# Normalising the targets on ScalarE, and a new order for VectorE's first mask

## The chip, the cores and the metric

The kernel runs on the 8 cores of one Trainium2 chip. Every core computes 256 of the 2048 output rows and repeats the shared part for itself; there is no exchange between cores. The metric is device time in microseconds (us) of the slowest core, the median of several runs.

## The reference

Two graph layers, with a normalised input to each. What bears on this case:

```python
h = jnp.maximum(_layernorm(x), 0.0)                  # x: 2048 x 256
# layer 0: one attention over all nodes
h0 = h @ W;  s1 = h0 @ a1;  s2 = h0 @ a2
e = leaky_relu(s1[:, None] + s2[None, :], 0.2)
e = where(adj > 0, e, -9e15)
x = x + elu(softmax(e, axis=1) @ h0)
h = jnp.maximum(_layernorm(x), 0.0)
# layer 1: 8 heads, targets attend to sources
hs, ht = layer_norm(h, ln1), layer_norm(h_target, ln1)    # each masked by nodemask
q = (ht @ Wq + bq) / sqrt(32);  k = hs @ Wk + bk;  v = hs @ Wv + bv
probs = softmax(where(adj != 0, q k^T, -1e30))
ht = layer_norm(ht + masked(probs v @ Wo + bo), ln2)
x = x + ht + gelu(ht @ W1) @ W2
```

The change is about the masked `layer_norm(h_target)` of a core's own 256 target rows, and about the first 128 rows of `e`.

## The kernel before

Five engines run lists of instructions written out by hand; each waits on semaphores, and none looks ahead in its list. The 2048 nodes are 16 tiles of 128 rows. `sb` makes buffers in SBUF; `pq`, `pt` and `pa` are the three pairs of accumulator banks that TensorE writes.

**Start.** The 16 tiles of `x` are normalised, transposed by TensorE (`turn_pair`), passed through a ReLU by ScalarE (`relu_pair`), and projected two tiles at a time (`project_pair(p)`, p from 0 to 7, L443). The projection is kept as two parts: ScalarE rounds it to `proj_a` (`high_pair`, L782) and VectorE subtracts to get `proj_b` (`low_pair`, L1068). `project_pair(p)` uses the banks of pair p - 2, so it waits until `high_pair(p - 2)` and `low_pair(p - 2)` are done. `high_pair` also copies the two scores per row to `s12` (L781). TensorE spreads the second score of four tiles over the partitions (`spread_group(g)`, L414), and ScalarE copies that to a stretch of 512 of `s2_row` (`copy_row(g)`, L786, semaphore `A_row`).

**Targets.** In the middle of this, VectorE takes statistics of the two target tiles (`target_stats`, L1163 to L1168). GpSimd makes the reciprocal root and multiplies it with the node mask (`queries`, L346 and L349, semaphore `Q_root`). VectorE then subtracts the mean and multiplies (`target_normed`, L1180), scales and shifts (`target_affine`, L1172 and L1175), and TensorE transposes and projects the result to queries after its last `spread_group`.

**Edges.** For every tile t, VectorE turns the adjacency rows into a mask of 0 or 2^100 (`mask_edges(t)`, L1074), adds it to `s2_row` and keeps the least value of a row (`mask_scores(t)`, L1096). The first tile is done in three parts as `s2_row` becomes ready (`mask_first_scores(0)`, `(1)`, `(2)`, L1089): the columns 0 to 1023 need two copied rows, 1024 to 1535 three, 1536 to 2047 four, and each part takes up the least value of the one before. The last part raises `B_least`. ScalarE bends and exponentiates a tile (`bend_scores`, `bend_part`, `exponentiate_part`, L841 to L861), TensorE transposes it (`turn_weights`), ScalarE and VectorE split it in two (`high_weights` L834, `low_weights` L1103), and TensorE multiplies three products of the parts with the projections (`weigh`, L510). Behind it runs a row of small steps per tile (`join`, L1118 to L1134, then GpSimd's L369 to L375, then ScalarE's `normalise`, L875) that make keys and values. The heads' attention and the dense layers follow from about 190 us.

The adjacency tiles come over one queue of transfers, issued in a written order. Tiles 0 to 2 are issued at the start; the fourth one waits for `project_pair(7)` and for `mask_edges(0)`.

VectorE's list around the change is:

```python
low_pair(3)
target_stats()
low_pair(4)
target_normed()
target_affine()
low_pair(5)
mask_edges(0)
mask_first_scores(0)
low_pair(6)
low_pair(7)
mask_first_scores(1)
mask_first_scores(2)
```

Of the kernel before, what the change touches and what calls it, by code (L numbers as in the profile page):

```python
# [25 lines left out]
ALU = mybir.AluOpType  # L26
ACT = mybir.ActivationFunctionType
# [7 lines left out]
P = 128  # L35
# [9 lines left out]
TT = ROWS // P  # L45
# [37 lines left out]
def build(nc, x, adj, node_cols, W0, attn0, h_target, ln1_rows, ln1_cols, Wkv, Wq, Wo, late_rows, W1, W2, out):  # L83
    ctx = ExitStack()
    with ctx:
        def sb(name, shape, dt=F32, scope=ctx):
            return scope.enter_context(nc.sbuf_tensor(name, shape, dt))
# [7 lines left out]
        def sems(names):  # L95
            return [sem(n) for n in names.split()]
# [9 lines left out]
        stats, mv, rstd = sb("stats", [P, NT, 6]), sb("mv", [P, NT, 2]), sb("rstd", [P, NT])  # L106
        less_mean, att_row = sb("less_mean", [P, XG]), sb("att_row", [1, 2 * D])
        tstats, tmv, trstd = sb("tstats", [P, TT, 6]), sb("tmv", [P, TT, 2]), sb("trstd", [P, TT])
        least = sb("least", [P, 2 * QUAD, QUAD])
        recip = sb("recip", [P, TT, HEADS])  # L110
        s12 = sb("s12", [P, NT, 2])
# [44 lines left out]
        target_rows, targetT = sb("target_rows", [P, TT, D], scope=graph), sb("targetT", [P, KC, ROWS], scope=graph)  # L156
# [40 lines left out]
        Q_stats, Q_var, Q_root, Q_normed, Q_affine, Q_turned, Q_copied, Q_proj, Q_whole = sems(  # L197
            "Q_stats Q_var Q_root Q_normed Q_affine Q_turned Q_copied Q_proj Q_whole")
# [12 lines left out]
        def after(eng, s, value):  # L211

            if value > 0:
                eng.wait_ge(s, value)
# [4 lines left out]
        def tile(t):  # L219
            return 0 <= t < NT  # L220
# [106 lines left out]
        def _(pool):  # L327
# [16 lines left out]
            def queries():  # L344
                pool.wait_ge(Q_var, 1)
                pool.tensor_tensor(trstd[:], tmv[:, :, 1:2].rearrange("p k o -> p (k o)"), minus_half[:, 0:TT], ALU.pow).then_inc(Q_root, 1)  # L346
                pool.wait_ge(node_made, 1)
                pool.wait_ge(Q_root, 1)
                pool.tensor_tensor(trstd[:], trstd[:], node[:, 0:TT], ALU.mult).then_inc(Q_root, 1)  # L349

            def lift():

                pool.wait_ge(key_value_in, 32)
                pool.tensor_scalar(bq_col, bq_col, -QSCALE, None, ALU.mult).then_inc(bq_scaled, 1)
                pool.tensor_tensor(lift_col[:], ln1b_col, ln1s_col, ALU.subtract).then_inc(lift_made, 1)
                pool.wait_ge(lift_made, 1)
                pool.tensor_scalar(lift_col[:], lift_col[:], 1.0 / D, None, ALU.mult).then_inc(lift_made, 1)

            lift()
            queries()  # L360
            pool.wait_ge(A_turned, PAIRS)
            pool.wait_ge(A_proj, PAIRS)
# [414 lines left out]
        def _(act):  # L777
            def high_pair(p):
                both = pq[:, p % 2, :].rearrange("p (t d) -> p t d", d=BANK)
                act.wait_ge(A_proj, p + 1)  # L780
                act.copy(s12[:, 2 * p:2 * p + 2, :], both[:, :, D:AUG]).then_inc(A_scores, 1)  # L781
                act.copy(proj_a[:, 2 * p:2 * p + 2, :], both[:, :, 0:D]).then_inc(A_high, 1)  # L782

            def copy_row(g):
                act.wait_ge(A_spread, g + 1)
                act.copy(s2_row[:, g * BANK:(g + 1) * BANK], pa[:, g % 2, :]).then_inc(A_row, 1)  # L786


            def relu_pair(p):
                act.wait_ge(A_turned, p + 1)  # L790
                act.activation(hT[:, :, p * 2 * P:(p + 1) * 2 * P], pt[:, p % 2, :].rearrange("p (c n) -> p c n", c=KC), ACT.Relu).then_inc(A_hT, 1)

            def relu_group(g):
                relu_pair(2 * g)
                relu_pair(2 * g + 1)
# [10 lines left out]

            normalise_group(0)
            relu_pair(0)
            normalise_group(1)
            relu_pair(1)  # L810
# [6 lines left out]
            copy_row(0)  # L817
            high_pair(4)
            relu_group(3)
            high_pair(5)  # L820
            copy_row(1)
            high_pair(6)
# [208 lines left out]
        def _(dve):  # L1031
# [32 lines left out]
            def low_pair(p):  # L1064

                both = pq[:, p % 2, :].rearrange("p (t d) -> p t d", d=BANK)
                dve.wait_ge(A_high, p + 1)
                dve.tensor_tensor(proj_b[:, 2 * p:2 * p + 2, :], both[:, :, 0:D], proj_a[:, 2 * p:2 * p + 2, :].bitcast(F32), ALU.subtract).then_inc(A_low, 1)  # L1068

            def mask_edges(t):  # L1070
                if tile(t):
                    dve.wait_ge(adj_loaded[t], 16)
                    after(dve, B_least, t - 1)
                    dve.tensor_scalar(edge_mask[:, t % 2, :], adj_in[:, t % ADJ_SLOTS, :], 0, MASKED, ALU.is_le, ALU.mult).then_inc(B_mask, 1)  # L1074
# [6 lines left out]
            def mask_first_scores(piece):  # L1081

                first, end, rows = ((0, 2 * BANK, 2), (2 * BANK, 3 * BANK, 3), (3 * BANK, 4 * BANK, 4))[piece]
                at = slice(first, end)
                dve.wait_ge(B_mask, 1)
                dve.wait_ge(A_row, rows)
                if piece:
                    dve.wait_ge(B_first, piece)
                dve.tensor_tensor_reduce(edge[:, 0, at], s2_row[:, at], edge_mask[:, 0, at], 1.0, first_least[:, piece - 1:piece] if piece else HIGHEST, ALU.add, ALU.min,  # L1089
                                         first_least[:, piece:piece + 1] if piece < 2 else edge_least[:, 0:1]).then_inc(B_least if piece == 2 else B_first, 1)  # L1090
# [69 lines left out]
            def target_stats():  # L1160
                dve.wait_ge(target_in, 32)
                for t in range(TT):
                    dve.bn_stats(tstats[:, t, :], target_rows[:, t, :]).then_inc(Q_stats, 1)  # L1163
                for t in range(TT):
                    dve.wait_ge(Q_stats, t + 1)
                    dve.bn_aggr(tmv[:, t, :], tstats[:, t, :]).then_inc(Q_stats, 1)
                dve.wait_ge(Q_stats, 2 * TT)
                dve.tensor_scalar(tmv[:, :, 1:2], tmv[:, :, 1:2], EPS, None, ALU.add).then_inc(Q_var, 1)  # L1168

            def target_affine():  # L1170
                dve.wait_ge(Q_normed, TT)
                dve.tensor_tensor(target_rows[:], target_rows[:], ln1s.rearrange("p (o d) -> p o d", o=1).broadcast_to([P, TT, D]), ALU.mult).then_inc(Q_affine, 1)  # L1172
                dve.wait_ge(Q_affine, 1)
                for t in range(TT):
                    dve.scalar_tensor_tensor(out=targets[:, t, :], in0=ln1b, scalar=node[:, t:t + 1], in1=target_rows[:, t, :], op0=ALU.mult, op1=ALU.add).then_inc(Q_affine, 1)  # L1175

            def target_normed():
                dve.wait_ge(Q_root, 2)
                for t in range(TT):
                    dve.tensor_scalar(target_rows[:, t, :], target_rows[:, t, :], tmv[:, t, 0:1], trstd[:, t:t + 1], ALU.subtract, ALU.mult).then_inc(Q_normed, 1)  # L1180

            def mask_and_least(n, heads=range(QUAD)):
                if 0 <= n < ROUNDS:
# [83 lines left out]
            x_normed(4)  # L1267
            low_pair(3)
            target_stats()
            low_pair(4)  # L1270
            target_normed()
            target_affine()
            low_pair(5)
            mask_edges(0)
            mask_first_scores(0)
            low_pair(6)
            low_pair(7)
            mask_first_scores(1)
            mask_first_scores(2)

            mask_edges(1)
# [125 lines left out]
```

## Time and profile before

| | |
|---|---|
| median of 3 runs | 295.49 us (295.1 to 295.51) |
| the profiled execution's own time | 295.49 us |
| its span, first to last instruction, slowest core (core 7) | 293.6 us |
| spans of the eight cores | 291.0 to 293.6 us |
| TensorE busy | 280.0 us, 95% |
| VectorE busy | 239.9 us, 82% |
| ScalarE busy | 216.5 us, 74% |
| GpSimd busy | 72.6 us, 25% |

In the profile PE is TensorE's multiplications, DVE is VectorE, ACT is ScalarE, POOL is GpSimd. Times in timelines count from the first instruction of the core's span. Instructions that follow each other on an engine overlap by about a tenth of a microsecond, so the start of the next one tells more than start plus duration. About 1.9 us of the time lie around the span.

### The profile page before, as it was taken

To read this page: it belongs to the slowest core of one execution; us is meant where nothing else is said; L and a number is where in the kernel's file an instruction comes from. 1 tells how busy PE (TensorE), PEld (TensorE's weight loads), DVE (VectorE), ACT (ScalarE), POOL (GpSimd) and SP (SyncE) were. 2 spreads that over 40 slices of the span, in tenths; PEclk is the share of its full clock that TensorE was granted. 3 is DMA by queue.
4 is the path that set the end of the run, shared out by engine and by line. 5 is a ranking of instruction groups with operands and counts; after the bars stand their busy time and mean duration, and the time that the engine had idled before them with its cause. 6 is when DMAs were issued, how large, how long until landed. Compare 5 with 4: busy or idle time off the path is not lost.

```text
span 293.6 us, 6460 instructions; the slowest of 8 cores (291.0 to 293.6 us)
## 1 busy us (share of the span) xinstructions
PE 280.0 (95%) x2446; PEld 239.7 (82%) x2446; DVE 239.9 (82%) x529; ACT 216.5 (74%) x359; POOL 72.6 (25%) x111
## 2 busy tenths in 40 slices
PE   7899988999999999999999999999999999899886
PEld 6588868899999999999999999756666666577676
DVE  1988999999999899898998867688888888945532
ACT  3255699898988899888998883429778788698441
POOL 2222000442123311233123331060199900002020
PEclk9799999999999999999999999999999999999999
DMA  6898394870442344313440000001700000000001
GB/s 174 233 319 278 125 279 165 230 199 27 164 144 65 118 161 161 144 42 142 161 161 2 0 2 2 1 0 57 233 1 3 2 2 0 2 2 3 1 0 38
DMA packets 7649, 28.22 MB, mean 96 GB/s; under 512 B 1089, under 2 KB 3649, under 8 KB 5058
## 3 DMA queue, kind: packets, MB, share of 16 engines
q1 hardware_dynamic: 7618, 27.80, 30.0%
q8 instruction: 20, 0.33, 0.4%
q14 instruction: 11, 0.09, 0.1%
HBM read 27.54 MB, written 0.26 MB: 95 GB/s over the span
## 4 chain that ended last, share of the span: by engine, by line
PE 74%; DVE 15%; issue 5%; ACT 3%; POOL 2%; DVEq 0%; POOLq 0%; ACTq 0%
PE pa L510 27%; PE pt L414 10%; PE pq L414 8%; PE pq L599 6%; PE pa L614 5%; PE pt L542 4%; PE pt L556 3%; PE pa L562 3%; PE pa L730 2%; PE pq L443 2%; DVE ring L1193 2%; DVE edge_mask L1074 2%; DVE edge L1096 2%; PE pq L710 1%; PE pa L580 1%
## 5 line engine op out<-in xcount | busy, mean ns | idle before, releaser
L510 PE MATMUL pa<-proj_a,weight_a 128*128 128x256 f32 x256 | 74.9, 293 | 1.0 <-DVE weight_b L1103 0.7
L510 PE MATMUL pa<-proj_a,weight_b 128*128 128x256 f32 x256 | 72.4, 283 | 0.0
L510 PE MATMUL pa<-proj_b,weight_a 128*128 128x256 f32 x256 | 72.3, 283 | 0.0
L510 PEld LDWEIGHTS pa<-proj_a,weight_a 128*128 128x128 f32 x256 | 48.7, 190 | 3.3 <-issue 3.2
L510 PEld LDWEIGHTS pa<-proj_b,weight_a 128*128 128x128 f32 x256 | 48.8, 191 | 0.0
L510 PEld LDWEIGHTS pa<-proj_a,weight_b 128*128 128x128 f32 x256 | 48.7, 190 | 0.0
L1103 DVE TENSOR_TENSOR weight_b<-pq,weight_a 128x1024 fp32r<-128x1024 f32 x32 | 39.1, 1223 | 6.0 <-ACT weight_a L834 5.7
L973 ACT ACTIVATE ring<-ring,least 128x1024 f32<-128x1024 f32 x32 | 37.0, 1157 | 7.3 <-DVE least L1193 7.3
L369 POOL TENSOR_TENSOR brstd<-own_var,minus_half 128x1 f32<-128x1 f32 x16 | 8.8, 550 | 120.0 <-DVE own_var L1134 120.0
L1193 DVE CUSTOM_DVE_ANT_0 ring<-pq,mask,least 128x512 f32<-128x512 f32 x48 | 33.8, 746 | 4.1 <-PE pq L599 4.1
L414 PE MATMUL pq<-ident,edge 128*128 128x128 f32 x256 | 33.4, 273 | 2.5 <-ACT edge L855 1.4
L414 PE MATMUL pt<-ident,ring 128*128 128x128 f32 x256 | 35.0, 279 | 0.8 <-ACT probs L980 0.3
L834 ACT CAST weight_a<-pq 128x1024 fp32r<-128x1024 f32 x32 | 32.5, 1014 | 2.5 <-PE pq L414 2.1
L1096 DVE CUSTOM_DVE_ANT_0 edge<-s_row,edge_mask 128x2048 f32<-128x2048 f32 x15 | 34.2, 2282 | 0.0
L414 PEld LDWEIGHTS pt<-ident,ring 128*128 128x128 f32 x256 | 28.4, 144 | 5.6 <-issue 3.9
L414 PEld LDWEIGHTS pq<-ident,edge 128*128 128x128 f32 x256 | 28.6, 140 | 3.7 <-ACT edge L855 2.2
L1201 DVE COPY probs<-pt 128x512 f32<-128x512 f32 x32 | 22.0, 689 | 10.4 <-PE pt L414 9.8
L861 ACT ACTIVATE edge<-edge,less_max 128x2048 f32<-128x2048 f32 x15 | 30.3, 2022 | 0.0
L843 ACT ACTIVATE edge<-edge,s 128x2048 f32<-128x2048 f32 x15 | 29.9, 1996 | 0.0
L614 PEld LDWEIGHTS pa<-probs,value 128*32 128x32 f32 x512 | 12.0, 109 | 11.9 <-issue 8.8
L980 ACT COPY probs<-pt 128x512 f32<-128x512 f32 x32 | 18.8, 588 | 3.4 <-PE pt L414 3.3
L599 PE MATMUL pq<-keyT,queryT 32*128 32x512 f32 x128 | 20.3, 639 | 0.5 <-issue 0.2
(179 smaller groups left out, 521.9 us busy)
## 6 DMA issues: line engine op xcount, KB each, us to landing
adj_in<-in_adj SPq DMA_DIRECT2D x18, 1024.0 KB, 6.3
x_tile<-in_x SPq DMA_DIRECT2D x16, 128.0 KB, 2.7
w<-in_W SPq DMA_DIRECT2D x2, 1024.0 KB, 8.2
x_in_rows<-in_x SPq DMA_DIRECT2D x3, 512.0 KB, 8.3
x_in_rows<-in_x SPq DMA_DIRECT2D x2, 256.0 KB, 4.3
key_value<-in_Wkv SPq DMA_DIRECT2D x1, 512.0 KB, 10.5
last_rows<-in_late_rows SPq DMA_DIRECT2D x1, 512.0 KB, 6.1
w<-in_W SPq DMA_DIRECT2D x1, 256.0 KB, 6.1
```

What stands on the lines that cost most here:

```text
L414: return pe.transpose(dst, src, ident[:])
L510: last = pe.matmul(pa[:, t % 2, 0:D], weights[:, h, k * P:(k + 1) * P], rows[:, j, :], start=(j == 0 and i == 0), stop=(j == NT - 1 and i ...
L599: pe.matmul(score_bank(i), queryT[here, m, t * P:(t + 1) * P], keyT[here, m, r * BANK:(r + 1) * BANK], start=True, stop=True).then_inc(C_q ...
L614: last = pe.matmul(pa[at:at + HD, u % 2, 0:P], value[:, c * BLK + k, u % HEADS, :], probs[:, c, k * P:(k + 1) * P], start=(c == 0), stop=( ...
L834: act.copy(weight_a[:, h, :], pq[:, h, :]).then_inc(B_a, 1)
L843: act.activation(here, here, ACT.Prelu, **bent_by).then_inc(B_leaky, 1)
L861: act.activation(here, here, ACT.Exp, bias=less_max[:, t:t + 1], scale=-1.0, accum_out=total[:, t:t + 1]).then_inc(B_exp, 1)
L973: act.activation(here, here, ACT.Exp, bias=least[:, u % (2 * QUAD), QUAD - 1:QUAD], scale=-1.0, accum_out=sums[:, u, half:half + 1]).then_ ...
L1096: dve.tensor_tensor_reduce(edge[:, t % SLOTS, :], s2_row[:], edge_mask[:, t % 2, :], 1.0, HIGHEST, ALU.add, ALU.min, edge_least[:, t:t + 1 ...
L1103: dve.tensor_tensor(weight_b[:, h, :], pq[:, h, :], weight_a[:, h, :].bitcast(F32), ALU.subtract).then_inc(B_b, 1)
L1193: dve.tensor_tensor_reduce(ring[:, slot, at], score_bank(i), mask[:, u // HEADS, at], 1.0, least[:, slot, r - 1:r] if r else HIGHEST, ALU. ...
L1201: dve.tensor_copy(probs[:, c, :], pt[:, c % 2, :]).then_inc(C_odd, 1)
```

## The change

- `target_normed` is taken out of VectorE. In its place ScalarE runs `normalise_targets` between `relu_group(3)` and `high_pair(5)`: two passes of scale and shift. The shift is the negative mean times the reciprocal root: VectorE writes the negative mean to the new `less_tmean` in `target_stats`, and GpSimd multiplies it, after its two instructions for `trstd`. ScalarE waits for that third one.
- `mask_edges(0)` moves up on VectorE, from behind `low_pair(5)` to the place of `target_normed`, ahead of `target_affine`.
- `mask_first_scores(1)` moves up, from behind `low_pair(7)` to directly behind `mask_first_scores(0)`.

```diff
+        less_tmean = sb("less_tmean", [P, TT])
...
                 pool.tensor_tensor(trstd[:], trstd[:], node[:, 0:TT], ALU.mult).then_inc(Q_root, 1)
+                pool.wait_ge(Q_root, 2)
+                pool.tensor_tensor(less_tmean[:], less_tmean[:], trstd[:], ALU.mult).then_inc(Q_root, 1)
...
+            def normalise_targets():
+                act.wait_ge(Q_root, 3)
+                for t in range(TT):
+                    act.activation(target_rows[:, t, :], target_rows[:, t, :], ACT.Identity, bias=less_tmean[:, t:t + 1], scale=trstd[:, t:t + 1]).then_inc(Q_normed, 1)
+
...
             relu_group(3)
+            normalise_targets()
             high_pair(5)
...
                 dve.wait_ge(Q_stats, 2 * TT)
+                dve.tensor_scalar(less_tmean[:], tmv[:, :, 0:1].rearrange("p k o -> p (k o)"), -1.0, None, ALU.mult)
                 dve.tensor_scalar(tmv[:, :, 1:2], tmv[:, :, 1:2], EPS, None, ALU.add).then_inc(Q_var, 1)
...
-            def target_normed():
-                dve.wait_ge(Q_root, 2)
-                for t in range(TT):
-                    dve.tensor_scalar(target_rows[:, t, :], target_rows[:, t, :], tmv[:, t, 0:1], trstd[:, t:t + 1], ALU.subtract, ALU.mult).then_inc(Q_normed, 1)
...
             low_pair(4)
-            target_normed()
+            mask_edges(0)
             target_affine()
             low_pair(5)
-            mask_edges(0)
             mask_first_scores(0)
+            mask_first_scores(1)
             low_pair(6)
             low_pair(7)
-            mask_first_scores(1)
             mask_first_scores(2)
```

## Rows read from the trace of the kernel before

**Rows 1.** The head of the page.

```profile
span 293.6 us, 6460 instructions; the slowest of 8 cores (291.0 to 293.6 us)
```

**Rows 2.** Busy time by stretch, core 7: its length, PE, PEld, DVE, ACT, POOL, PEclk, DMA, GB/s.

```profile
35.00:42.00 7.00, 5.59 (x33) 4.37 (x33) 7.00 (x8) 6.83 (x10) 0.00 (x0) 1.00 0.90 263
42.00:64.00 22.00, 20.15 (x165) 19.17 (x165) 21.46 (x37) 20.64 (x26) 4.78 (x8) 1.00 0.67 202
64.00:190.00 126.00, 125.55 (x1059) 123.15 (x1058) 111.34 (x212) 103.95 (x145) 30.05 (x53) 1.00 0.27 92
```

**Rows 3.** Timeline of VectorE, core 7: start, duration, engine, line, operation, idle before.

```profile
25.44 0.69 DVE L1068 TENSOR_TENSOR proj_b<-pq,proj_a 128x512 fp32r<-128x512 f32 x1
26.52 0.73 DVE L1180 TENSOR_SCALAR target_rows<-target_rows,tmv,trstd 128x256 f32<-128x256 f32 x2 [0.39 <-POOL trstd L349]
27.29 0.69 DVE L1172 TENSOR_TENSOR target_rows<-target_rows,affine_rows 128x512 f32<-128x512 f32 x1
...
28.82 0.68 DVE L1068 TENSOR_TENSOR proj_b<-pq,proj_a 128x512 fp32r<-128x512 f32 x1
29.42 1.22 DVE L1074 TENSOR_SCALAR edge_mask<-adj_in 128x2048 bf16<-128x2048 int32 x1
30.67 1.22 DVE L1089 CUSTOM_DVE_ANT_0 edge<-s_row,edge_mask 128x1024 f32<-128x1024 f32 x1
...
33.95 0.75 DVE L1089 CUSTOM_DVE_ANT_0 edge<-s_row,edge_mask,first_least 128x512 f32<-128x512 f32 x1 [0.17 <-DVE first_least L1089]
```

**Rows 4.** Timeline of TensorE, core 7: the last projection, the first transposes of edges.

```profile
29.79 1.91 PE L443 MATMUL pq<-w,hT 128*128 128x258 f32 x8
...
37.41 1.09 PE L414 MATMUL pq<-ident,edge 128*128 128x128 f32 x8 [0.48 <-ACT edge L855]
```

**Rows 5.** Timelines of VectorE, TensorE and ScalarE on core 2.

```profile
28.03 0.68 DVE L1068 TENSOR_TENSOR proj_b<-pq,proj_a 128x512 fp32r<-128x512 f32 x1
...
28.86 1.98 PE L443 MATMUL pq<-w,hT 128*128 128x258 f32 x8 [0.99 <-DVE proj_b L1068]
...
31.79 0.58 ACT L786 COPY s_row<-pa 128x512 f32<-128x512 f32 x1 [0.25 <-PE pa L414]
```

**Rows 6.** Transfer of adjacency tile 0, core 7: its issue, microseconds until it landed.

```profile
L278 SPq DMA_DIRECT2D adj_in<-in_adj x1: 583/583/583, 7.2 to 7.2; - x1
...
DMA to landing us min/median/max: 13.6/13.6/13.6
```

**Rows 7.** Timeline of VectorE, core 7: two small instructions in a row.

```profile
4.62 0.17 DVE L1046 TENSOR_SCALAR less_mean<-mv 128x2 f32<-128x2 f32 x1
4.69 0.16 DVE L1047 TENSOR_SCALAR mv<-mv 128x2 f32<-128x2 f32 x1
```

**Rows 8.** Chain of waits, core 7: start, microseconds, what.

```profile
9.98 1.09 ACT x_in_rows L805 x2
```

**Rows 9.** Timeline of GpSimd, core 7: the targets' reciprocal root and its product.

```profile
25.43 0.72 POOL L346 TENSOR_TENSOR trstd<-tmv,minus_half 128x2 f32<-128x2 f32 x1 [2.02 <-DVE tmv L1168]
26.29 0.20 POOL L349 TENSOR_TENSOR trstd<-trstd,node 128x2 f32<-128x2 f32 x1
```

**Rows 10.** GpSimd's L373 (min/median/max ns); GpSimd and VectorE timelines around 63 and 72 us.

```profile
L373 POOL TENSOR_SCALAR less_bmean<-bmv,brstd x16: 264/1332/2384, 54.8 to 192.2; 128x1 f32<-128x1 f32 x16
...
63.21 0.27 POOL L373 TENSOR_SCALAR less_bmean<-bmv,brstd 128x1 f32<-128x1 f32 x1
63.40 2.28 DVE L1096 CUSTOM_DVE_ANT_0 edge<-s_row,edge_mask 128x2048 f32<-128x2048 f32 x1
...
72.42 1.33 POOL L373 TENSOR_SCALAR less_bmean<-bmv,brstd 128x1 f32<-128x1 f32 x1
72.48 1.22 DVE L1074 TENSOR_SCALAR edge_mask<-adj_in 128x2048 bf16<-128x2048 int32 x1
73.83 0.19 POOL L375 TENSOR_TENSOR less_bmean<-less_bmean,node 128x1 f32<-128x1 f32 x1
```

**Rows 11.** Timeline of ScalarE, core 7: the last copied row.

```profile
32.64 0.59 ACT L786 COPY s_row<-pa 128x512 f32<-128x512 f32 x1 [0.25 <-PE pa L414]
```

## The prediction

> **What bounds the kernel now.** I read the page first, then the chain of waits, then busy time by stretch, then the four engines' timelines from 24 to 42 us side by side, and last every GpSimd instruction that was long for its kind. The page says TensorE and looks like the whole answer; the last instruction comes 293.6 us after the first [rows 1]. By stretch it is less simple [rows 2]: from 64 to 190 us TensorE has no gap to speak of (125.55 of 126 us), but from 35 to 42 us VectorE is busy 7.00 of 7.00 us and TensorE 5.59, and from 42 to 64 us VectorE has 21.46 of 22. So whatever moves VectorE's first large pass after 34.6 us moves the moment at which TensorE's dense stretch begins, and with it the end. A microsecond there is a microsecond of the total; there is no idle VectorE time between 34.6 and 50 us in which it could get lost.
>
> What VectorE does before 34.6 us is in [rows 3]. `low_pair(4)` starts at 25.44, `target_normed` waits 0.39 us for GpSimd and starts at 26.52, `target_affine` at 27.29, `low_pair(5)` at 28.82, `mask_edges(0)` at 29.42, then the three parts of the first tile, the last one at 33.95. That start, 33.95, is the figure that I follow. TensorE is close behind: `project_pair(7)` needs `low_pair(5)` and starts at 29.79, only 0.29 us after it [rows 3, 4]; it had no idle time before it, so the two are nearly tied. Core 2 shows the tie broken: there `low_pair(5)` runs from 28.03 to 28.71, TensorE sits idle 0.99 us and starts the pair at 28.86, 0.15 after, and the last `copy_row` of ScalarE begins 2.93 us after that and takes 0.58 [rows 5]. The last part of the first tile needs that `copy_row(3)`. So in the new order a late `low_pair(5)` comes back to VectorE by way of TensorE and ScalarE.
>
> **The change, part by part.** Removed from VectorE: `target_normed`, 26.52 to 27.29, 0.77 us. Its 0.39 us wait ahead goes too, since `mask_edges(0)` needs only its adjacency tile, issued at 7.2 us and landed 13.6 us later, 20.8 us [rows 6], over 5 us early. The reordering alone would also fold `mask_first_scores(1)` in ahead of `low_pair(6)`. It needs three copied rows instead of two, and two ends bound the cost: nothing, if ScalarE is done, or a wait.
>
> Added: one small VectorE instruction, 0.07 us from start to start [rows 7]; one GpSimd product; two ScalarE passes of 128x256, 1.09 us for a pair of this shape [rows 8]; and the handovers between them, about 0.03 each (26.29 plus 0.20 to 26.52, [rows 3, 9]). Against it the work taken from VectorE was 0.77 us. The path from variance to normalised rows becomes longer, and `target_affine` stands on it, with `low_pair(5)` queued behind it on VectorE.
>
> Now the part that I weigh most. GpSimd's power runs from 25.43 for 0.72, its product starts 0.14 later [rows 9]. With the added instruction this is 25.50 to 26.22, and 26.36. `mask_edges(0)` now starts 0.60 after `low_pair(4)`, as it did after `low_pair(5)` [rows 3]: 26.04, to 27.26. So the products fall inside it. What the trace shows of that pair [rows 10]: the same small GpSimd line L373, 0.27 us at 63.21, has a median of 1.33 over its 16; at 72.42 it takes 1.33 and ends at 73.75, and VectorE's mask pass runs from 72.48 to 73.70. From 72 to 174 us it repeats whenever the pass comes right behind. GpSimd stands still until 0.05 us after the mask pass has ended. The bounds for the first product are therefore 0.20 us, if it is spared, and until 27.31, if it is held. I take held: it starts 0.32 us into a pass, as clearly inside as any row.
>
> The Trainium skill ("SBUF — State Buffer", section "SBUF: two separate sides") calls the port pair that VectorE and GpSimd share an exclusive lock, which the one that starts first keeps for its whole instruction. The trace agrees on the blocking, not on who wins: at 72.42 GpSimd started 0.06 earlier and was the one held. By that rule the mask pass would wait for the power's end at 26.22, 0.18 later than I take it, and the total be 0.18 longer.
>
> The working, for core 7, the slowest: the first product ends 27.31; the second starts 0.08 later and takes 0.19 [rows 10], 27.58. ScalarE from 27.61 for 1.09, 28.70. `target_affine` at 28.73, where before it was 27.29: 1.44 late, with VectorE idle about 1.5 us after the mask pass. From it to `low_pair(5)` are 1.53 [rows 3]: 30.26, ending 0.68 later at 30.94. `project_pair(7)` at 31.09, instead of 29.79. The last `copy_row` starts 2.93 later and takes 0.58 [rows 5]: 34.60. The last part of the tile starts at 34.63, instead of 33.95: **0.68 us late**.
>
> VectorE's own work gives an earlier time, so it isn't the bound: `mask_first_scores(0)` at 30.86, the second part 1.39 later (the pass of 1.22, and 0.17 until the running minimum is there, [rows 3]) at 32.25, and both low pairs behind it, each 0.6 and the second waiting for ScalarE's rounding: near 34.4.
>
> **What is queued behind the new waits.** On ScalarE `normalise_targets` waits for GpSimd until 27.6 and holds `high_pair(5)` and `copy_row(1)` until 28.6; both are done near 29.8. Their users come later: the spread directly ahead of `project_pair(7)` needs only the small copy, near 28.8, and that pair stood at 29.79 before and stands at 31.09 now; `low_pair(5)` is at 30.26, the first part at 30.86. Cost nothing, with under 1 us to spare; without this cover it would be the 1.09 us of the two passes. On GpSimd what follows waits for the last projection anyway. On the DMA queue the fourth adjacency tile waits for the last projection too and is issued about 1.4 us later; between that and its mask VectorE has over ten microseconds of other passes, of which the full stretch from 35 to 42 us is a part [rows 2], so it stays hidden. TensorE reaches the first transposes of edges 1.37 late by its own queue (1.30, and 0.07 for a pair started from rest, [rows 4, 5]), and the 0.48 idle ahead of them takes up a part: 0.89 late. ScalarE's first weights follow that; VectorE has two masks and a full pass to do before it wants them, so I count its own 0.68, and keep the other 0.21 for the range.
>
> Sum against the profiled execution's own time: 293.6 + 0.68 of span and the 1.9 around it is 296.2, and as the profiled time, 295.49, is also the median of the runs, the median should be 295.49 + 0.68 = 296.2, 0.23% more. About 0.2%, or 0.59 us, is what can be told from no change here.
>
> **The rivals.**
> (a) The power is caught too. It has 0.18 us left when the mask pass starts. For being spared: at 63.21 a GpSimd instruction with 0.08 left got through [rows 10]. For being caught: 0.18 is more than that. If its write waits until 27.31, the products end at 27.92 instead of 27.58: shift 1.02, 296.5. If instead VectorE waits for it, 0.86, 296.35.
> (b) The products are not held. Then they end at 26.83, ScalarE at 27.95, `target_affine` at 27.98, 0.69 late; the last part at 33.88, 0.07 early: 295.4, no change. The gain in VectorE's work is then eaten by the tie between `low_pair(5)` and `project_pair(7)`. Against it stand the 1.33 rows.
> (c) Faster. The last `copy_row` ended at 33.23 [rows 11]; if it stayed there the last part would start at 33.26, and VectorE has its other work done by then (33.95 less the 0.39 wait and the 0.77 of `target_normed` is 32.8): 0.69 early, 294.8. It decides when `low_pair(5)` ends by 29.64, that is when ScalarE has normalised both tiles by 27.40. Even unheld I get 27.95, so the two ScalarE passes would have to cost half of their rows.
> (d) The delay is partly swallowed between 42 and 64 us, where TensorE or ScalarE and not VectorE end some wait: 0.3 late, 295.8. For it: the chain wanders over all four engines there. Against it: VectorE's 21.46 of 22.
> (e) TensorE's rest of 1.3 us before the last projection makes its granted clock fall to 1.2 GHz. Against it: core 2 rested 0.99 and its pair took 1.98 against 1.91 without a rest [rows 4, 5]. At half the clock the pair would take up to twice as long: about 2 us more, 298.
>
> **How the numbers follow.** Forecast 45%, (a) 18%, (b) 18%, (c) 8%, (d) 6%, (e) 5%. The forecast's 0.68 is close to the bound of 0.59, and the runs of before spread over 0.4 us, so I count two thirds of it as slower, all of (a) and (e) but a little: 0.53 slower; the rest of it, (b) and (d): 0.38 no change; (c) and a little of (b): 0.09 faster. The range leaves out (c), (e) and the far edges: from 295.2, just under (b), to 296.8, above (a).
>
> **What would show it.** In the changed kernel: the mask pass at about 26.0 and GpSimd's product of `trstd` long, over 0.9 us, ending within 0.1 of the pass; VectorE idle about 1.5 us before `target_affine`, released by ScalarE's `target_rows`; `project_pair(7)` with over 1 us idle before it, released by VectorE's `proj_b`; the last part of the tile started by ScalarE's `s_row`, 0.7 late against the start of the projections. A product of 0.2 us makes it (b). A last part at or before 33.9, with the pair not waiting, makes it (c) and me wrong. A power of over 1.5 us makes it (a).

## The result, and the profile after

The changed kernel is slower: 296.54 us against 295.38, ratio 1.0036, 95% interval 1.0025 to 1.0048. The medians are 1.16 us apart, and by the ratio it is 1.06; the forecast was 0.68, and rival (a), in which GpSimd's power is caught too, gave 1.02. Some executions fall into a slower state of the chip (here one of the eight before, at 325.92 us, and two of the eight after, at 310.54 and 315.95); medians are of all executions, ratios and their intervals of the others alone. The profiled span is 294.7 us (core 1), against 293.6 [rows 1].

GpSimd's timeline after, the same stretch as [rows 9]: start, duration, engine, line, operation, idle before.

```profile
25.49 1.77 POOL L347 TENSOR_TENSOR trstd<-tmv,minus_half 128x2 f32<-128x2 f32 x1 [0.93 <-DVE tmv L1178]
27.40 0.20 POOL L350 TENSOR_TENSOR trstd<-trstd,node 128x2 f32<-128x2 f32 x1
27.67 0.19 POOL L352 TENSOR_TENSOR less_tmean<-less_tmean,trstd 128x2 f32<-128x2 f32 x1
```

The power of 2 elements per partition takes 1.77 us where it took 0.72, and ends at 27.26. VectorE's timeline after, to be held against [rows 3], says what ends there:

```profile
25.24 0.16 DVE L1178 TENSOR_SCALAR tmv<-tmv 128x2 f32<-128x2 f32 x1
25.39 0.69 DVE L1077 TENSOR_TENSOR proj_b<-pq,proj_a 128x512 fp32r<-128x512 f32 x1
26.00 1.22 DVE L1083 TENSOR_SCALAR edge_mask<-adj_in 128x2048 bf16<-128x2048 int32 x1
29.02 0.69 DVE L1182 TENSOR_TENSOR target_rows<-target_rows,affine_rows 128x512 f32<-128x512 f32 x1 [1.81 <-ACT target_rows L795]
...
30.55 0.68 DVE L1077 TENSOR_TENSOR proj_b<-pq,proj_a 128x512 fp32r<-128x512 f32 x1
31.15 1.22 DVE L1098 CUSTOM_DVE_ANT_0 edge<-s_row,edge_mask 128x1024 f32<-128x1024 f32 x1
...
35.02 0.75 DVE L1098 CUSTOM_DVE_ANT_0 edge<-s_row,edge_mask,first_least 128x512 f32<-128x512 f32 x1 [0.24 <-ACT s_row L789]
```

The mask pass runs from 26.00 to 27.22, at its usual 1.22 us; the power ends 0.04 behind it. The mask fills what was a wait of 0.39 us and opens one of 1.81. The last part of the first tile is started by ScalarE's `s_row`, at 35.02 instead of 33.95.

TensorE and ScalarE after, against [rows 4, 5] and [rows 11]:

```profile
31.38 1.98 PE L446 MATMUL pq<-w,hT 128*128 128x258 f32 x8 [1.47 <-DVE proj_b L1077]
...
38.47 1.09 PE L417 MATMUL pq<-ident,edge 128*128 128x128 f32 x8
```
```profile
27.90 1.09 ACT L795 ACTIVATE target_rows<-target_rows,less_tmean,trstd 128x256 f32<-128x256 f32 x2 [1.55 <-POOL less_tmean L352]
...
34.30 0.59 ACT L789 COPY s_row<-pa 128x512 f32<-128x512 f32 x1 [0.25 <-PE pa L417]
```

`project_pair(7)` starts 1.59 us later than it did and had 1.47 us of idle ahead. ScalarE waited 1.55 us for GpSimd before its two passes. The first transposes of edges now have no idle ahead, 38.47 against 37.41.

How the loss goes on from there needs no story. From the start of the last part to the end of the span were 259.65 us before (293.6 - 33.95) and are 259.68 after. In the kernels below that leave the rest as it is this distance lies between 259.5 and 259.8. So the time of every one can be read from that one start, and to be rid of differences between cores in the first 24 us I count it from the start of `low_pair(4)`: 8.51 us before, 9.63 after. I call this the **stretch**. That GpSimd is **held** means here that one of its instructions lasts until a pass of VectorE has ended.

### The profile page after: what moved, and what is told of

Read it like the earlier page. It is cut to its first block, busy times and chain, and to the rows that moved or that the text cites. A ratio compares the mean times of both kernels' runs of the same rounds, so it can differ in the third digit from the quotient of the medians.

```text
span 294.7 us, 6462 instructions; the slowest of 8 cores (292.5 to 294.7 us)
## 1 busy us (share of the span) xinstructions
PE 280.0 (95%) x2446; PEld 239.6 (81%) x2446; DVE 239.4 (81%) x528; ACT 217.2 (74%) x361; POOL 73.7 (25%) x112
## 4 chain that ended last, share of the span: by engine, by line
PE 70%; DVE 15%; issue 5%; DMA 3%; ACT 3%; POOL 3%; SPq 1%; DVEq 0%; ACTq 0%; POOLq 0%
PE pa L513 27%; PE pt L417 9%; PE pq L417 8%; PE pq L602 6%; PE pa L617 5%; PE pt L545 4%; PE pt L559 3%; DMA x_in_rows<-in_x 3%; PE pa L733 2%; DVE ring L1198 2%; DVE edge L1105 2%; PE pq L713 1%; DVE stats L1045 1%; DVE x_in_rows L1061 1%; PE pa L583 1%
```

## The experiments

Theory H: the mask pass holds GpSimd still; `target_affine` waits for GpSimd and ScalarE, and `low_pair(5)` and `project_pair(7)` wait behind it. Theory R: the way over GpSimd's third instruction and ScalarE is longer by itself, wherever the mask stands. Each was timed beside the kernel before, on the same chip as it. e1, e2, e6, e7 and e11 are edits of the changed kernel, and so is e5; e3, e4 and e8 are edits of the kernel before; e9 is e5 with one more edit, and e10 is e8 with the same one.

| kernel | stretch, us | power, us | median, us (before) | ratio (95%) |
|---|---|---|---|---|
| before | 8.51 | 0.72 | 295.38 | 1 |
| changed | 9.63 | 1.77 | 296.54 (295.38) | 1.0036 (1.0025 to 1.0048) |
| e1_mask_back | 9.22 | 0.73 | 295.99 (295.40) | 1.0019 (1.0010 to 1.0028) |
| e2_mask_waits | 8.56 | 0.73 | 295.34 (295.40) | 0.9998 (0.9989 to 1.0006) |
| e3_mask_only | 9.27 | 0.73, product 1.02 | 296.22 (295.40) | 1.0033 (1.0020 to 1.0047) |
| e4_parts_only | 8.52 | 0.72 | 295.33 (295.40) | 0.9994 (0.9985 to 1.0003) |
| e5_pair_first | 7.92 | 1.80 | 294.78 (295.47) | 0.9970 (0.9951 to 0.9989) |
| e6_mask_pieces | 8.88 | 0.78 to 1.01 | 295.81 (295.47) | 1.0020 (1.0006 to 1.0034) |
| e7_mask_odd | 9.63 | 1.81 | 296.57 (295.47) | 1.0037 (1.0023 to 1.0051) |
| e8_pair_first_vector | 7.92 | 0.73, product 1.02 | 294.85 (295.47) | 0.9977 (0.9968 to 0.9986) |
| e9_two_masks | 8.76 | 1.79 | 295.29 (295.38) | 0.9990 (0.9965 to 1.0015) |
| e10_two_masks_vector | 10.93 | 0.73 | 296.06 (295.38) | 1.0031 (1.0019 to 1.0043) |
| e11_mean_after | 10.82 | 0.72 to 1.75 | 296.48 (295.38) | 1.0043 (1.0030 to 1.0056) |

Stretch and power are of the slowest core of the profile; where a range stands for the power, it is of all cores. e8's are of its core 0, since another core with the same span, 292.8 us, got its node column late (the transfer that GpSimd's list waits for ahead of these instructions). In the profiles of e10 and e11 the slowest core is one that began `low_pair(4)` early and then waited for a transfer, so their stretches are long by that too.

### e1: the mask back in its place

```diff
 low_pair(4)
-mask_edges(0)
 target_affine()
 low_pair(5)
+mask_edges(0)
 mask_first_scores(0)
```

> The changed kernel with mask_edges(0) put back behind low_pair(5); ScalarE still normalises. The distance from the start of low_pair(4) to the start of the last part of the first tile was 8.51 us before and 9.63 after. Theory H (the mask pass on VectorE holds GpSimd's power until it ends, and all that waits for GpSimd is late): the power is back at 0.72 us, low_pair(5) ends near 30.2 on the clock of the kernel before, project_pair(7) starts 0.5 late, and VectorE's own list, with the mask behind the late pair, gives a distance of 9.15: about 296.0 us, ratio 1.002. Theory R (the longer way over three GpSimd steps and ScalarE alone makes it slow, wherever the mask is): distance 9.6 or more, no better than the changed kernel, 296.5.

Stretch 9.22 (9.15 expected under H), 295.99 us. The power is 0.73, `target_affine` starts 2.56 us behind `low_pair(4)`, where in the changed kernel it was 3.63. So of the 3.63 about 1.07 is the hold. What e1 still loses, 0.71 us of stretch, is the longer way itself: before, `target_affine` started 1.85 behind `low_pair(4)`, and here VectorE waits 1.87 us for ScalarE with nothing in the gap.

### e2: the mask kept clear of GpSimd

```diff
 low_pair(4)
+dve.wait_ge(Q_root, 3)
 mask_edges(0)
```

> The changed kernel, in which VectorE waits for GpSimd's third target instruction before it starts mask_edges(0), so that the two never overlap. This delays the mask by 0.8 us on purpose. H: the power takes 0.72, the products 0.2 each, the mask runs beside ScalarE's two passes, target_affine starts near 28.1 instead of 29.0, distance about 8.6, 295.5 us, ratio 1.000 to 1.001: a later mask makes the kernel faster than the changed one. R: the mask is only later, nothing gets faster: 296.5 or more.

One added wait, in which VectorE does nothing for 0.74 us, and the kernel is about 1.1 us faster than the changed one (ratios 0.9998 and 1.0036) and equal to the one before. VectorE and GpSimd of this kernel:

```profile
25.43 0.69 DVE L1077 TENSOR_TENSOR proj_b<-pq,proj_a 128x512 fp32r<-128x512 f32 x1
26.86 1.23 DVE L1083 TENSOR_SCALAR edge_mask<-adj_in 128x2048 bf16<-128x2048 int32 x1 [0.74 <-POOL less_tmean L352]
28.00 0.69 DVE L1182 TENSOR_TENSOR target_rows<-target_rows,affine_rows 128x512 f32<-128x512 f32 x1
...
33.99 0.75 DVE L1098 CUSTOM_DVE_ANT_0 edge<-s_row,edge_mask,first_least 128x512 f32<-128x512 f32 x1 [0.24 <-ACT s_row L789]
```
```profile
25.49 0.73 POOL L347 TENSOR_TENSOR trstd<-tmv,minus_half 128x2 f32<-128x2 f32 x1 [2.08 <-DVE tmv L1178]
26.36 0.19 POOL L350 TENSOR_TENSOR trstd<-trstd,node 128x2 f32<-128x2 f32 x1
26.63 0.20 POOL L352 TENSOR_TENSOR less_tmean<-less_tmean,trstd 128x2 f32<-128x2 f32 x1
```

R falls here as the cause of the loss: the way over ScalarE is the same as in the changed kernel, and the loss is gone. What R is worth is e1's 0.71 us, when nothing fills the time; here the mask fills it. These rows are also rival (b) of the prediction acted out, though with one more wait: unheld, the last part is 0.05 us from where it was before, and the 0.77 us taken from VectorE bring nothing.

### e3: the early mask alone

```diff
 low_pair(4)
+mask_edges(0)
 target_normed()
 target_affine()
 low_pair(5)
-mask_edges(0)
 mask_first_scores(0)
```

> The kernel before with one edit, mask_edges(0) moved up between low_pair(4) and target_normed; VectorE still normalises. H: the power is 1.7 to 1.8 us, trstd is ready at 27.6 instead of 26.5, target_normed starts 1.1 late, low_pair(5) too, distance near 9.5, 296.4 us, ratio 1.003: the mask alone makes the whole loss, without ScalarE. R: the mask fills VectorE's 0.39 us wait, distance 8.1 to 8.5, 295.1 to 295.4.

Slower by 0.33%, with VectorE normalising as before; most of the change's loss is in this one move. But on the three slowest cores (5, 6 and 7) the hold came at another place than I had expected. Core 5:

```profile
25.12 0.73 POOL L346 TENSOR_TENSOR trstd<-tmv,minus_half 128x2 f32<-128x2 f32 x1 [2.01 <-DVE tmv L1168]
25.99 1.02 POOL L349 TENSOR_TENSOR trstd<-trstd,node 128x2 f32<-128x2 f32 x1
```
```profile
25.13 0.69 DVE L1068 TENSOR_TENSOR proj_b<-pq,proj_a 128x512 fp32r<-128x512 f32 x1
25.74 1.22 DVE L1074 TENSOR_SCALAR edge_mask<-adj_in 128x2048 bf16<-128x2048 int32 x1
27.04 0.73 DVE L1180 TENSOR_SCALAR target_rows<-target_rows,tmv,trstd 128x256 f32<-128x256 f32 x2
```

The power had 0.11 us left when the pass started and ran through; the product behind it started inside the pass and took 1.02 instead of 0.20, to 27.01, 0.05 behind the pass. That is the case of the forecast. The stretch is 9.27 where I had said 9.5. On the other five cores it went as expected, in the same execution: the power was held, and the stretch is 9.58 or 9.59. Core 4:

```profile
24.41 1.68 POOL L346 TENSOR_TENSOR trstd<-tmv,minus_half 128x2 f32<-128x2 f32 x1 [2.01 <-DVE tmv L1168]
```
```profile
24.84 1.22 DVE L1074 TENSOR_SCALAR edge_mask<-adj_in 128x2048 bf16<-128x2048 int32 x1
```

The power had 0.29 us left there when the pass started.

### e4: the two parts in a row alone

```diff
 mask_first_scores(0)
+mask_first_scores(1)
 low_pair(6)
 low_pair(7)
-mask_first_scores(1)
 mask_first_scores(2)
```

> The kernel before with one edit, mask_first_scores(1) moved up behind mask_first_scores(0). Both theories: 8.50, no change, 295.4 us; the 0.17 us turn round for the running minimum stands between the first two parts instead of between the last two. A rival, that the pair in a row delays low_pair(6) and with it TensorE, would give 0.3 us or more.

8.52, 295.33 us, no change, as expected: the 0.17 us for the running minimum only changes its place.

### e5: the last projection taken out from behind the targets

```diff
 # ScalarE
-normalise_targets()
 high_pair(5)
 copy_row(1)
+normalise_targets()
...
 # VectorE
 mask_edges(0)
-target_affine()
 low_pair(5)
 mask_first_scores(0)
+target_affine()
 mask_first_scores(1)
```

> The changed kernel, with low_pair(5) taken out from behind the targets. ScalarE does high_pair(5) and copy_row(1) ahead of normalise_targets; VectorE's list is low_pair(4), mask_edges(0), low_pair(5), mask_first_scores(0), target_affine, mask_first_scores(1), low_pair(6), low_pair(7), mask_first_scores(2). Nothing is done about GpSimd, so its power is held as long as in the changed kernel. H with the second half of the prediction (the hold costs only because low_pair(5), and with it project_pair(7), stood behind it): low_pair(5) near 28.1, project_pair(7) on time at 29.8, the last part at 33.3, distance 7.9 against 8.51 before and 9.63 after: 0.7 us faster than before, 294.8, ratio 0.998. R (ScalarE's way itself costs): distance 8.5 or more, 295.4 or slower. A third, that the gain is lost to TensorE's own list before the first transposes of edges: distance 7.9, but the time only 0.3 to 0.5 us better.

Faster than both, 0.3% against the kernel before (interval 0.1% to 0.5%). The hold is all there, and costs nothing:

```profile
25.69 1.80 POOL L347 TENSOR_TENSOR trstd<-tmv,minus_half 128x2 f32<-128x2 f32 x1 [2.08 <-DVE tmv L1178]
```
```profile
28.25 0.69 DVE L1077 TENSOR_TENSOR proj_b<-pq,proj_a 128x512 fp32r<-128x512 f32 x1 [0.79 <-ACT proj_a L785]
...
30.01 0.69 DVE L1182 TENSOR_TENSOR target_rows<-target_rows,affine_rows 128x512 f32<-128x512 f32 x1
...
33.55 0.75 DVE L1098 CUSTOM_DVE_ANT_0 edge<-s_row,edge_mask,first_least 128x512 f32<-128x512 f32 x1
```
```profile
29.99 1.91 PE L446 MATMUL pq<-w,hT 128*128 128x258 f32 x8
...
37.00 1.09 PE L417 MATMUL pq<-ident,edge 128*128 128x128 f32 x8
```

`low_pair(5)` waits for ScalarE's rounding and nothing else, `project_pair(7)` has no idle ahead of it, and the stretch is 7.92. The 0.69 us of rival (c) are there once `low_pair(5)` is in time: 0.59 in the stretch, 0.69 between the medians, 0.89 by the ratio.

### e6: the mask in four pieces

```diff
-dve.tensor_scalar(edge_mask[:, t % 2, :], adj_in[:, t % ADJ_SLOTS, :], 0, MASKED, ALU.is_le, ALU.mult).then_inc(B_mask, 1)
+pieces = 4 if t == 0 else 1
+for k in range(pieces):
+    at = slice(k * N // pieces, (k + 1) * N // pieces)
+    done = dve.tensor_scalar(edge_mask[:, t % 2, at], adj_in[:, t % ADJ_SLOTS, at], 0, MASKED, ALU.is_le, ALU.mult)
+done.then_inc(B_mask, 1)
```

> The changed kernel with mask_edges(0) written as four instructions of 512 columns in place of one of 2048. If GpSimd is held for as long as one VectorE instruction runs, it gets in between two of them: the power ends by about 26.5 (1.0 us instead of 1.77) and each product waits at most for the end of a piece, so that the chain ends near 27.2 instead of 27.9; target_affine starts 0.6 earlier than in the changed kernel, distance near 9.0, 295.9 us. If VectorE keeps GpSimd out as long as it has such instructions in a row, the power stays at 1.8 and nothing is gained: distance 9.7, 296.6.

Core 3 of this kernel, whose node column came in time:

```profile
25.45 0.88 POOL L347 TENSOR_TENSOR trstd<-tmv,minus_half 128x2 f32<-128x2 f32 x1 [2.09 <-DVE tmv L1182]
26.48 0.21 POOL L350 TENSOR_TENSOR trstd<-trstd,node 128x2 f32<-128x2 f32 x1
26.76 0.26 POOL L352 TENSOR_TENSOR less_tmean<-less_tmean,trstd 128x2 f32<-128x2 f32 x1
```
```profile
25.88 1.42 DVE L1086 TENSOR_SCALAR edge_mask<-adj_in 128x512 bf16<-128x512 int32 x4
28.18 0.69 DVE L1186 TENSOR_TENSOR target_rows<-target_rows,affine_rows 128x512 f32<-128x512 f32 x1 [0.88 <-ACT target_rows L795]
```

The same columns in four instructions cost VectorE 0.20 us more, and all three GpSimd instructions get in between the pieces: 0.88, 0.21, 0.26. The hold lasts as long as one instruction. 295.81 us, as expected (295.9). Of the 1.12 us that the change adds to the stretch 0.75 are gone; in time it is 0.34 us behind the kernel before by the medians and 0.59 by the ratio. It stays behind e2 since the three instructions need 1.57 us from start to end, against 1.34 there: the stretch of this core is 8.89, and that of e2's core 0, where the power also starts 0.17 behind `low_pair(4)`, 8.67.

### e7: the mask with an odd number of columns

```diff
-dve.tensor_scalar(edge_mask[:, t % 2, :], ...).then_inc(B_mask, 1)
+for at in (slice(0, N - 1), slice(N - 1, N)) if t == 0 else (slice(0, N),):
+    done = dve.tensor_scalar(edge_mask[:, t % 2, at], ...)
+done.then_inc(B_mask, 1)
```

> The changed kernel with mask_edges(0) as 2047 columns and then 1, the same values. The Trainium skill (Advanced Engine Details and Errata, VectorE Performance Modes) ties the fast mode over two ports to outer sizes that are both even or both odd and equal, so by the page this pass may or may not stay fast. By the measured passes: if it stays at about 1.2 us, the power is held as before, distance 9.7. If it becomes slow, about 2.2 us by the elements of mask_scores (2.28 for the same columns), and GpSimd is held by any long VectorE pass, the power ends near 28.3 and the distance is about 10.6. If it becomes slow and only the fast form holds GpSimd, the power is 0.73, the products 0.2, target_affine starts when the pass ends near 28.3 instead of 29.0, and the distance is about 8.9 in spite of the slower mask.

The pass stayed fast, 1.28 us for both instructions, so this one doesn't tell what it was made for. The power was 1.81, the stretch 9.63, all as in the changed kernel. Whether a mask at half the speed would leave GpSimd alone stays open. That only a fast pass holds it is ruled out by the kernel before: `mask_scores` takes 2.28 us for as many columns, and on core 7 L373, 0.27 us when it is left alone, lasts until 0.05 us behind it.

```profile
54.80 2.38 POOL L373 TENSOR_SCALAR less_bmean<-bmv,brstd 128x1 f32<-128x1 f32 x1
57.27 0.19 POOL L375 TENSOR_TENSOR less_bmean<-less_bmean,node 128x1 f32<-128x1 f32 x1
```
```profile
54.85 2.28 DVE L1096 CUSTOM_DVE_ANT_0 edge<-s_row,edge_mask 128x2048 f32<-128x2048 f32 x1
57.05 1.22 DVE L1103 TENSOR_TENSOR weight_b<-pq,weight_a 128x1024 fp32r<-128x1024 f32 x1
```

Nor does every long pass hold it: L375 stands inside `low_weights` (L1103, 57.05 to 58.27), which reads one of its inputs from the accumulator banks, and takes its usual 0.19.

### e8: the order of e5, with VectorE normalising

```diff
 low_pair(4)
-target_normed()
-target_affine()
+mask_edges(0)
+target_normed()
 low_pair(5)
-mask_edges(0)
 mask_first_scores(0)
+target_affine()
+mask_first_scores(1)
 low_pair(6)
 low_pair(7)
-mask_first_scores(1)
 mask_first_scores(2)
```

> The kernel before, all normalising on VectorE, with its list reordered: low_pair(4), mask_edges(0), target_normed, low_pair(5), mask_first_scores(0), target_affine, mask_first_scores(1), low_pair(6), low_pair(7), mask_first_scores(2). GpSimd's product is held by the mask as in e3_mask_only, but target_normed starts right behind the mask anyway, and low_pair(5) follows at 28.1, when ScalarE has its half. Then the last part waits for copy_row(3) alone: distance 7.9, the same as expected of e5_pair_first: 294.8 us, ratio 0.998. That would say that the order is what matters and not the engine that normalises. If this one is slower than e5_pair_first by 0.3 us or more, VectorE's 0.77 us counts after all.

7.92 and 294.85 us, the same as e5. On cores 0, 2 and 5 the hold falls on the product (1.01 to 1.02), on 4, 6 and 7 on the power (1.68); the stretch is 7.91 to 7.92 on the first three and 8.01 on the others. On core 0 `target_normed` starts right behind the mask, and `low_pair(5)` is in time. ScalarE's help was worth nothing there: in e5 VectorE stands idle for those 0.8 us.

### e9 and e10: the second mask moved up too

```diff
 mask_edges(0)
+mask_edges(1)
...
 mask_first_scores(2)
-mask_edges(1)
 mask_edges(2)
```

> e5_pair_first with mask_edges(1) moved up too, directly behind mask_edges(0), into the 0.79 us in which VectorE waits there for ScalarE. The second mask takes 1.14 off VectorE's list behind the first tile and delays low_pair(5) by 0.35, to 28.6, still ahead of what project_pair(7) at 29.9 needs. GpSimd is held by both masks in turn, its last product ends near 28.9 instead of 28.1, ScalarE normalises 0.3 later, and nobody waits for that. The last part starts 8.1 behind low_pair(4), 0.2 later than in e5_pair_first, and VectorE's first mask_scores 0.9 earlier. If VectorE's list alone sets the time behind it: 0.9 us faster than e5_pair_first, 293.9, ratio 0.995. If ScalarE's and TensorE's first steps on tile 0 set it, which are not earlier: 294.8 as e5_pair_first or 0.2 worse.

> The same move of mask_edges(1) in e8_pair_first_vector, where VectorE normalises. Its list has no gap there, so target_normed (0.77) comes behind both masks, low_pair(5) near 29.3 instead of 28.1, project_pair(7) about 0.2 late, and the last part 8.7 behind low_pair(4): 0.8 later, with 1.14 saved behind it. 294.5 us, between e8_pair_first_vector and e9_two_masks. The difference to e9_two_masks, 0.6, is what ScalarE's taking over is worth, if anything.

Both kernels have this edit. Both times missed: 295.29 and 296.06 us. On some cores, the slowest among them, the second adjacency tile hadn't landed; VectorE of e9 and then of e10, each on its slowest core:

```profile
27.56 1.23 DVE L1083 TENSOR_SCALAR edge_mask<-adj_in 128x2048 bf16<-128x2048 int32 x1 [0.60 <-DMA adj_in<-in_adj]
```
```profile
27.88 1.23 DVE L1074 TENSOR_SCALAR edge_mask<-adj_in 128x2048 bf16<-128x2048 int32 x1 [2.12 <-DMA adj_in<-in_adj]
```

In e10 `low_pair(5)` stood behind that, and TensorE idled 2.18 us before its last projection. In e9 the last part was 0.84 us later than in e5 (8.76 against 7.92). The pass of 1.14 us that was taken away behind it shortened the rest by 0.35 only, from 259.65 to 259.30; the span is that of e5, 293.2, because this core began `low_pair(4)` 0.49 us earlier than e5's. The transfer isn't the whole reason, then. On cores 3, 5, 6 and 7 of e9 the tile had landed, and there the stretch is 8.00, against 7.70 on the cores of e5 that began alike (the power 0.17 or 0.18 behind `low_pair(4)`), and the rest 0.3 shorter: nothing gained. The first transposes of edges start 3.44 us behind the last part in e9 and 3.45 in e5; that way, over ScalarE and TensorE, doesn't pass through the mask that was moved, as the second branch of the expectation has it.

What ScalarE's help is worth under a full VectorE list can be read from cores on which both masks ran without a wait. Core 3 of e10 has a stretch of 8.72, the 8.7 expected, and core 0 of e9 8.01; core 0 of e10 has 8.89 and core 3 of e9 8.00. That is 0.71 and 0.89 us, about the 0.77 of `target_normed`. What it would be in time isn't shown, since other cores set that.

### e11: the variance first

```diff
-dve.tensor_scalar(less_tmean[:], tmv[:, :, 0:1].rearrange("p k o -> p (k o)"), -1.0, None, ALU.mult)
 dve.tensor_scalar(tmv[:, :, 1:2], tmv[:, :, 1:2], EPS, None, ALU.add).then_inc(Q_var, 1)
+dve.tensor_scalar(less_tmean[:], tmv[:, :, 0:1].rearrange("p k o -> p (k o)"), -1.0, None, ALU.mult).then_inc(Q_var, 1)
...
 pool.wait_ge(Q_root, 2)
+pool.wait_ge(Q_var, 2)
```

> The changed kernel with its two small VectorE instructions swapped: first the variance, which lets GpSimd's power start, then the negative mean, with a semaphore of its own. In e3_mask_only, without the negative mean, the power began as low_pair(4) did, had 0.11 us left when the mask started, and took 0.73; in the changed kernel it began 0.10 later, had 0.22 left, and took 1.77. If it is that 0.07 to 0.10 us that tips it, the power is 0.73 here, the first product is held until the mask has ended, the last product ends 0.34 earlier, and the distance is 9.3 instead of 9.63: 296.2 us, ratio 1.0025. If the hold has another reason, the power stays at 1.7 and the distance at 9.6.

The time missed: 296.48 us, expected 296.2. The profile shows both answers. GpSimd on core 1, then on core 2, of the same execution:

```profile
25.10 0.72 POOL L347 TENSOR_TENSOR trstd<-tmv,minus_half 128x2 f32<-128x2 f32 x1 [2.02 <-DVE less_tmean L1179]
25.97 1.01 POOL L350 TENSOR_TENSOR trstd<-trstd,node 128x2 f32<-128x2 f32 x1
```
```profile
24.49 1.75 POOL L347 TENSOR_TENSOR trstd<-tmv,minus_half 128x2 f32<-128x2 f32 x1 [2.02 <-DVE less_tmean L1179]
26.38 0.20 POOL L350 TENSOR_TENSOR trstd<-trstd,node 128x2 f32<-128x2 f32 x1
```

On core 1 it is as expected: its last product ends at 27.25, and the stretch is 9.30. On core 2 and four others (3, 5, 6 and 7) the power was held for 1.75 all the same: there `low_pair(4)` began 0.07 behind the last small instruction and not 0.18 as on core 1, so that the mask came 0.50 behind the start of the power and not 0.62. On the slowest core the node column was late and the hold fell on yet another GpSimd instruction, 1.31 us. Which instruction is caught turns on a tenth of a microsecond and differs from core to core. To start the power a little earlier is no cure; to keep it off the path is.

## Why the prediction was right, and where it was off

**The bound, right.** "A microsecond there is a microsecond of the total": the distance from the last part to the end is 259.65 before and 259.68 after. The reason given, a full VectorE, is only part of it: e9 took 1.14 us of VectorE's work out of that distance, and it became 0.35 shorter. ScalarE's and TensorE's work on the first tile waits for the last part as well, and its first transposes come 3.44 us behind that part in e9, 3.45 in e5; that this is why a shift is carried in full is argued from these rows, not tested.

**The hold, right in kind.** The mask pass ended with GpSimd's instruction 0.04 behind it; e2 took the overlap away and the loss went; e6 cut the pass in pieces, and 0.75 of the 1.12 us in the stretch went.

**The term that was mis-sized** is the power, "With the added instruction this is 25.50 to 26.22": I let it run through a pass starting at 26.04 and held only the product. It ended at 27.26, so the products ended at 27.86 instead of 27.58, and `target_affine` began at 29.02 instead of 28.73. That is rival (a) in its first form: 27.92 and a shift of 1.02, measured 1.07. I had given it 18%. So the time fell into the range, 295.2 to 296.8, because the range was drawn wide enough for (a); the branch that the forecast stood on, power spared and product held, is not what happened.

It could have been read from [rows 10]. The row of sparing had 0.08 us left, and it stood ahead of `mask_scores` (L1096) and not of a mask pass. The row of 72.42, used only for the product, is an instruction that had *begun* before the mask and was caught: 0.06 of its 0.27 us were over and 0.2 left, on twelve tiles alike. The power was put at 0.18 left. The profiles of all these kernels now narrow it. With the early mask in one pass or two, and the power begun before it, the power ran through on nine cores, with 0.10 or 0.11 us left when the mask started (e3, e8, e10, e11), and was caught on 48, with 0.17 to 0.66 left, core 2 of the changed kernel among those at 0.17. On core 1 here it had 0.22 left, in e3 0.11: the added VectorE instruction makes part of that difference, since the power starts 0.10 behind `low_pair(4)`, in e3 0.01 ahead of it. It isn't that instruction as such, as e11 shows.

**The Trainium skill's rule on who wins** ("SBUF — State Buffer", section "SBUF: two separate sides": who starts first keeps the shared pair for the whole instruction) is borne out in the blocking but not in who wins: the power started 0.51 us ahead of the mask and was the one that stood, and the mask took 1.22 as always. By that rule the shift would have been 0.86. e6 shows that the hold lasts for one VectorE instruction.

By the Trainium skill ("Advanced Engine Details and Errata", section "VectorE Performance Modes") the fast mode stands where both outer sizes are odd and equal, as they are in e7, so that the pass had to stay fast. It did: 1.28 us.

**The way back over TensorE, right.** Forecast from core 2's rows: last projection 0.15 behind `low_pair(5)`, `copy_row(3)` 2.93 behind that. Measured: 31.23 to 31.38, and 34.30, 2.92 later. TensorE's own list came close but wasn't the last: by the forecast's rule the first transposes would be 1.18 late (1.59 and 0.07, less the idle 0.48), and they were 1.06 late, beside VectorE's 1.07, with no idle ahead of them.

**The queue on ScalarE, right.** `high_pair(5)` and `copy_row(1)` were held to 30.00. On core 0 a spread waited 0.84 us for them, hidden behind the wait for `low_pair(5)`.

**The two unknown ends.** The two parts in a row are worth nothing (e4). The prices of (b) and (c) were right, in kernels whose lists let them happen: 295.34 in e2 against the 295.4 that I had put on (b), 294.78 in e5 against 294.8 for (c). (d) and (e) did not show: nothing was swallowed, and the last projection took 1.98 after a rest of 1.47, as after 0.99 before; the granted clock was 1.00 of full speed on core 1 from 28 to 36 us.

**The chances.** Slower had only 0.53, no change 0.38. The doubt came from a forecast of 0.68 beside a bound of 0.59. Read as above, [rows 10] would have moved weight from the forecast to (a), which lies clear of that bound.

## What to carry to other kernels

A wait on an engine isn't free room: before filling it, look at what the awaited engine does in it, and whether the filler stops it. Here a 0.39 us wait filled with useful work became 1.81. Before moving work to another engine, ask which of its users stands behind it in a list without needing it. Taking `low_pair(5)` out from behind the targets was worth 0.6 to 0.7 us by the medians (e5, e8), and it made no difference there which engine normalised. And before filling a list further, look at whether the data has landed, and whether the engine relieved is the only one on the way: the second mask moved up brought nothing.

## What the runs showed of the hardware

- A GpSimd instruction on 2 elements per partition stands still while VectorE's mask pass (int32 to bfloat16, 2048 columns, 1.22 us) runs, until 0.03 to 0.06 us behind it. The power is caught though it began up to 0.55 us earlier: with 0.10 or 0.11 us left it ran through (nine cores), with 0.17 or more it was caught (48 cores).
- Where the power began at the start of the pass or inside it, it ended later behind it: 0.51 us (core 5 of e7, begun 0.01 inside) and 0.58 (core 4 of e11, begun 0.10 inside). A product of 0.2 us begun 0.25 inside the pass ended 0.05 behind it.
- `mask_scores` (2.28 us) holds GpSimd in the same way, L373 for 2.38 us. `low_weights` (1.22 us) leaves L375 at 0.19.
- VectorE's pass isn't lengthened: 1.21 to 1.23 us, with GpSimd waiting or not.
- Four passes of 512 columns take 1.42 us and let GpSimd in between; GpSimd's three instructions then need 1.57 us from start to end, against 1.34 undisturbed (e2) and 2.37 held.
